# Edge network: mask and result read from PSUM, gradient parts formed during the last fetch, fetch of sums by source moved from group 22 to group 27

## The chip, the cores and the metric

The kernel runs on one core of a Trainium2 chip, as one launch. The metric is the device time of that core in microseconds, the median of the runs.

## The reference

A graph with 6250 nodes of 32 features and 106250 edges (50000 random edges in both directions and one loop per node, sorted by target) goes through four blocks, each added to its input after a layer norm and a relu:

- block 0: attention over the edges of each node with 4 heads of 8;
- block 1: five graph convolutions with graph norm;
- block 2: the gradient with respect to the node features of a scalar energy, which is where the change lies;
- block 3: mean of the neighbours and a linear layer with relu.

Block 2, cut to what matters:

```python
h   = segment_sum(w / denom[dst] * z[src], dst)          # attention of the block
h1  = segment_sum((h @ W_encK.T + b_encK)[src], dst)
K   = mlp3(h1, K_w0, K_b0, K_w1, K_b1, K_w2, K_b2)       # one row per node
ue  = (h @ W_p1.T + b_p1)[src] + (h @ W_p2.T + b_p2)[dst]
U   = mlp3(ue, U_w0, U_b0, U_w1, U_b1, U_w2, U_b2)       # one row per edge
H   = sum(segment_sum(K[src] * U, dst))
out = dHdx @ J.T - dHdx @ D.T
```

with mlp3(h) = relu(tanh(h w0' + b0) w1' + b1) w2' + b2. For the gradient each edge needs the hidden relu layer of U (its sums by source node give the gradient with respect to K) and the gradient at the first hidden layer, d = (1 - tanh^2) * ((mask * K') w1), where the mask says where the relu is above zero. d is summed by source node and by target node. All is float32.

## The kernel before, in words

Edges are laid out as 128 partitions of J = 832 edges. The three passes over the edges (`PASSES`: scores, umlp, dsum) each take 2 * IT = 26 steps of CJ = 32 edges per partition. Nodes are laid out as 128 partitions of NT = 50.

**The pass umlp** is the edge network. It goes in the order of source nodes. For step k (buffers alternate, b = k % 2):

- SyncE waits for `free{b}` (step k-2 is finished with the buffers), then loads K' and A' of the edges (`XK` into the one buffer `UX`, 2 MB) and the target's part (`A2E` into `UG2[b]`, 1 MB), the latter after GpSimd has stored it (`staged_kept`).
- ScalarE (`source_act`, L1965) turns `UX` into `UXP[b]`, by feature; `mask_act` (L1969, L1971) writes the mask of equal neighbours; `up_act` takes the tanh of four pieces (L1977), and for each of four groups of 8 edges copies the transposed piece out of PSUM (L1980) and writes the relu of the product from PSUM `psO` to `UM[b]` (L1982); `sums_act` turns the scanned `UM` to rows and stores them to `R[128]` (L1989, L1991). In the loop for step k its order is: `mask_act(k+1)`, four copies for the way down (L2003), `sums_act(k-1)`, `up_act(k+1)`, the store of d of step k to `DE` (L2009), `source_act(k+2)`.
- VectorE: `slope` = -tanh^2 into `UG2[b]` (L1737); four masks times K' into `UHB`, read from `UM[b]` and `UXP[b]` (L1741); `spread_step(k+1)`, which scans K' and A' along the edges (L575, L580, L582) and adds the target's part (L1729); four times d = (slope + 1) * the product from PSUM `DTURN` into `UDR[b]` (L1751); then `free{b}`; then a copy of d into the second half of `UM[b]` (L1756) and the scan of `UM[b]` by source (L575, L580, L582).
- TensorE: `up_pe` and `down_pe`, each four groups of four transposes (L2137) and eight matmul records (L2156 up, L2173 down), and in `up_pe` one bias matmul (L2151). `psO`, `psT` and `DTURN` have two banks each.

**GpSimd** issues all indirect DMAs, one after the other, each of 128 rows. Before and during the pass it fetches the target's part for 52 groups of 16 columns (L456, from `TB["a2"]`) and stores each group (L2264); the step k needs groups 2k and 2k+1. After that it reads d back, group by group (L2291, two groups ahead, needs the store of step c // 2), and puts it into the order of target nodes (L459, into `XD`, 52 groups of 16). After group c == 22 it runs `ends_pool("umlp")`: it waits for `carried` (pass umlp finished), fetches `joined`, waits for `join`, puts it back, and fetches the last row of each source node's run, 50 fetches, into `HD`. VectorE signals `join` in `ends_dve` only after `ahead_dve`, a stage of other work (block 2's attention weights for the way back, its inputs and outputs by DMA) that begins when the pass is over. VectorE signals `hd_made` when these 50 fetches are in.

**The way back through K**: TensorE turns `HD` (200 transposes, L717, in `to_features_pe`), three layers and `to_nodes_pe` give `GK`, and then `dense_pe("dh1")` multiplies 50 tiles of the adjacency (`cells_t`, 3.2 MB each, loaded by SyncE in `tiles_sp`, L635; TensorE L650). `amid_puts` paces these loads with the puts: tile t waits for put group 26 + t * 24 // 50.

**The pass dsum** starts after the last put: 26 steps that read `XD` (L2018), scan it (L580) and store it (L2035). Then `ends_pool("dsum")` fetches 50 times into `DD`; then `DD` is turned by feature into `DFM2` (L717, VectorE L1823), the result of dh1 is copied to `DH_FM` (L1826), and `to_nodes_pe("dhf")` (L699, L704) sums DFM1 * WD1, DFM2 * WD2 and DH_FM in PSUM for 50 node columns (VectorE L1831).

`made` is one counter for the marks of the list `MADE`, in its order.

## Time and profile before

| | us |
|---|---|
| median of 3 runs | 14670.95 |
| lowest and highest run | 14449.69, 14786.74 |
| the profiled execution, its own time | 14544.69 |
| its span | 14542.9 |
| TensorE, VectorE, ScalarE, GpSimd busy | 5652.3, 4618.9, 2839.2, 6340.1 |
| mean granted TensorE clock, share of full | 0.627 |

All durations are of the profiled execution. Times of day are microseconds from the start of its span. A row of a timeline gives the start, the duration, the engine, the line, what is written and read, how many instructions are merged in it, and in brackets the idle time before it and what ended it. PEld is the weight load of TensorE, ACTq and SPq the DMA issues of ScalarE and SyncE.

### The profile page before, as it was taken

The numbers are of one execution on the slowest core, as the hardware profiler recorded it, in microseconds if no ns is written. First come the engines' busy times: TensorE is split into PE (matmuls) and PEld (weight loads), VectorE is DVE, ScalarE is ACT, GpSimd is POOL, SyncE is SP. The second block draws the span as 40 slices with busy tenths as digits, with TensorE's granted clock in tenths as the row PEclk, the third lists the DMA queues.
The fourth block names the chain that finished last, engine by engine and source line by source line (L and its number), as shares of the span: only waits on it lengthen the run. The fifth ranks groups of instructions, "written<-read, shape, count | busy, mean of one in ns | idle before, by whom it ended". The sixth has DMA issues, their size and how long they took to land.

```text
span 14542.9 us, 89257 instructions
## 1 busy us (share of the span) xinstructions
PE 5652.3 (39%) x33607; PEld 2621.0 (18%) x33607; DVE 4618.9 (32%) x6086; ACT 2839.2 (20%) x2203; POOL 6340.1 (44%) x6251
## 2 busy tenths in 40 slices
PE   0000000046655743333347567644402300044975
PEld 0000000045541210000012112212302300012322
DVE  4565500034430010000000079703715750032870
ACT  0111000000000000000000079602513670022960
POOL 5555577755540057777740000115777806701000
PEclk5555555555557965555569788866656655566987
DMA  5444230067779931111139955585524593186988
GB/s 192 155 169 162 78 43 21 21 231 287 288 281 396 418 139 46 37 46 46 37 157 418 396 212 181 187 330 207 179 67 151 217 378 111 46 347 277 359 316 378
DMA packets 987471, 2910.75 MB, mean 200 GB/s; under 512 B 198168, under 2 KB 547467, under 8 KB 936824
## 3 DMA queue, kind: packets, MB, share of 16 engines
q1 hardware_dynamic: 753570, 2579.72, 46.4%
q0 software_dynamic: 213744, 171.38, 4.9%
q10 hardware_dynamic: 19814, 155.07, 2.6%
q8 instruction: 216, 3.54, 0.1%
q14 instruction: 127, 1.04, 0.0%
HBM read 2027.96 MB, written 877.74 MB: 200 GB/s over the span
## 4 chain that ended last, share of the span: by engine, by line
issue 28%; PE 17%; another core or an unknown queue 17%; DMA 16%; DVE 8%; ACT 5%; POOL 4%; DVEq 2%; ACTq 2%; SPq 0%; POOLq 0%
PE ps L650 10%; DMA arena<-cells_w 8%; DMA arena<-cells_t 4%; POOL arena L456 3%; DMA arena<-cells_c 2%; ACT arena L803 2%; ACTq L802 2%; PE ps L1066 2%; ACT arena L801 2%; PE ps L827 1%; DVE arena L955 1%; PE ps L1045 1%; ACT arena L1965 1%; DVEq L819 1%
## 5 line engine op out<-in xcount | busy, mean ns | idle before, releaser
L650 PE MATMUL ps<-arena 128*32 128x400 f32 (+2 forms) x12200 | 2664.9, 713 | 2786.1 <-issue 1589.1
L650 PEld LDWEIGHTS ps<-arena 128*32 128x32 f32 (+1 forms) x12200 | 718.5, 151 | 4726.6 <-issue 3285.6
L459 POOL DMA_INDIRECT cells_c<-arena x832 | 864.7, 1039 | 1179.8 <-DVEq L202 905.8
L827 PE MATMUL ps<-arena 128*33 128x400 f32 x6400 | 1167.6, 518 | 337.2 <-DVE arena L820 329.1
L668 DVE COPY carry<-ps 64x128 f32<-64x128 f32 (+1 forms) x5 | 1.5, 295 | 3950.0 <-PE ps L650 3950.0
L459 POOL DMA_INDIRECT sorted<-arena x832 | 805.6, 968 | 574.8 <-DVE arena L1027 299.6
L456 POOL DMA_INDIRECT arena<-t_kv,idx x832 | 801.3, 963 | 569.7 <-DMA idx<-in_src 316.3
L459 POOL DMA_INDIRECT xd<-arena x832 | 886.2, 1065 | 304.2 <-issue 298.5
L459 POOL DMA_INDIRECT cells_t<-arena x832 | 888.2, 1068 | 276.6 <-issue 276.6
L456 POOL DMA_INDIRECT arena<-t_a,arena x832 | 873.6, 1050 | 283.3 <-issue 283.3
L459 POOL DMA_INDIRECT cells_w<-arena x832 | 852.3, 1024 | 287.6 <-issue 287.6
L456 POOL DMA_INDIRECT ends_s<-upto_rows_s,last_s x1 | 1.0, 985 | 1915.4 <-DMA upto_rows_s<-upto_s 1915.4
L1045 PE MATMUL ps<-arena 128*128 128x150 bf16 (+3 forms) x1456 | 219.4, 291 | 1577.2 <-issue 935.0
L1343 ACT ACTIVATE norm_cols<-norm_cols 128x1 f32<-128x1 f32 x5 | 1.0, 203 | 4155.1 <-DVE norm_cols L1325 4155.1
L814 DVE TENSOR_TENSOR arena<-arena 128x1600 f32<-128x1600 f32 x332 | 604.3, 1820 | 97.2 <-ACT arena L805 44.1
L820 DVE SCALAR_TENSOR_TENSOR arena<-arena 128x1600 f32<-128x1600 f32 x332 | 606.1, 1826 | 26.2
L969 PE MATMUL ps<-arena 128*128 128x50 bf16 x832 | 72.4, 219 | 1378.4 <-DVE arena L957 877.0
L580 DVE TENSOR_TENSOR_SCAN arena<-ps,arena 128x512 f32<-128x512 f32 (+2 forms) x494 | 591.4, 1263 | 14.3 <-issue 7.2
L827 PEld LDWEIGHTS ps<-arena 128*33 128x33 f32 x6400 | 366.8, 114 | 1135.7 <-issue 676.3
L803 ACT ACTIVATE arena<-arena,half 128x1600 f32<-128x1600 f32 x332 | 541.0, 1629 | 23.2 <-issue 0.4
L717 PE MATMUL ps<-ident,arena 64*64 64x64 f32 x600 | 75.6, 284 | 1198.8 <-issue 1198.8
L1077 ACT COPY arena<-ps 128x200 f32<-128x200 f32 x208 | 67.8, 326 | 2358.7 <-remote 1840.9
(526 smaller groups left out, 9442.7 us busy)
## 6 DMA issues: line engine op xcount, KB each, us to landing
arena<-cells_w SPq DMA_DIRECT2D x250, 3200.0 KB
arena<-cells_c SPq DMA_DIRECT2D x100, 3200.0 KB
cells_w<-arena SPq DMA_DIRECT2D x50, 3200.0 KB
cells_c<-arena SPq DMA_DIRECT2D x50, 3200.0 KB
cells_t<-arena SPq DMA_DIRECT2D x50, 3200.0 KB
arena<-cells_c SPq DMA_DIRECT2D x100, 1600.0 KB
arena<-cells_t SPq DMA_DIRECT2D x100, 1600.0 KB
arena<-cells_t SPq DMA_DIRECT2D x50, 3200.0 KB
```

The costliest lines, as they stand in the source:

```text
L456: return pool.indirect_dma_start(dst, None, table, bass.IndirectOffsetOnAxis(ap=index, axis=0))
L459: return pool.indirect_dma_start(table, bass.IndirectOffsetOnAxis(ap=index, axis=0), source, None)
L580: dve.tensor_tensor_scan(to[:, piece], mask[:, 0:n * CJ], buf[:, piece], 0.0, ALU.mult, ALU.add)
L650: mm = pe.matmul(bank[base + k][g * f:(g + 1) * f, 0:m], rows_of, tile[:, g * width + at:g * width + at + m], start=first, stop=last, skip ...
L801: act.activation(groups_of(TANH[b]), piece_of(OTHER[phase], h), ACT.Tanh, bias=own[:, t:t + 1])
L802: act.drain()
L803: last = act.activation(EXPO[b], TANH[b], ACT.Exp, scale=0.5, bias=half[:])
L814: last = dve.tensor_tensor(groups_of(EXPO[b]), groups_of(EXPO[b]), piece_of(RING[p], h), ALU.mult)
L820: dve.scalar_tensor_tensor(TANH[b], TANH[b], -1.0, EXPO[b], ALU.add, ALU.mult).then_inc(S["weighed"], 1)
L827: last = pe.matmul(bank[4 * kind + 2 * h + c][64 * g:64 * g + 33, 0:400], own[:, t, :], moving[:, at:at + 400], start=t == 0, stop=t == NT ...
L1045: return pe.matmul(bank[4][:, a * NT:b * NT].rearrange("p (c h) -> p c h", h=NT), hot_lo[k % 2][:, i * P:(i + 1) * P], hot_hi[k % 2][:, i ...
L1066: pe.matmul(to[:, 0:NT], packT[k % 2][:, i * P:(i + 1) * P], snap[k % 2][:, i * NT:(i + 1) * NT], start=True, stop=True, skip_group_check= ...
```

## The change

Five things change.

1. VectorE reads the relu's argument for the mask from PSUM `psO` in place of the relu in `UM[b]`. `psO` comes free only after that read, so TensorE's `up_pe` waits for `umlp_slope` too.
2. VectorE no longer forms the slope. ScalarE takes the square of the tanh (`tanh_act`, one instruction over 2048 columns), the sign goes into the weights once (`down` times -1), and d = (tanh^2 - 1) * product.
3. VectorE writes d twice from PSUM, to `UDR[b]` and to the second half of `UM[b]`, in place of a write and a copy. `free{b}` and `umlp_taken` follow the second write.
4. ScalarE's `up_act` is split: groups 0 and 1 before the store of d and `source_act(k+2)`, groups 2 and 3 behind them.
5. Of the gradient, the parts DFM1 * WD1 and DH_FM are multiplied before `DD` has come, and DFM2 * WD2 is added after it; `dh_made` comes ahead of `dd_made`; `DD` is turned through banks 4 to 7. `ends_pool("umlp")` runs after group 27 in place of 22, and tile t of dh1 waits for put group 33 + t * 18 // 50.

```diff
@@ VectorE, umlp
+            down = weights[:, WAT["U1"][0]:WAT["U1"][0] + P]
+            dve.tensor_scalar(down, down, -1.0, None, ALU.mult)
...
-                dve.wait_ge(S["umlp_tanh"], UG * (k + 1))
-                dve.scalar_tensor_tensor(slope, rows(UT, 64), -1.0, rows(UT, 64), ALU.mult, ALU.mult)
                 for u in range(UG):
                     t = slice(8 * u, 8 * u + 8)
                     dve.wait_ge(S["umlp_relu"], UG * k + u + 1)
-                    dve.scalar_tensor_tensor(hb[:, t, :], turned(UM[b], 64)[:, t, :], 0.0, turned(UXP[b], 64)[:, t, :], ALU.is_gt,
+                    dve.scalar_tensor_tensor(hb[:, t, :], psO[u % 2].rearrange("p (j f) -> p j f", f=64), 0.0, turned(UXP[b], 64)[:, t, :], ALU.is_gt,
                                              ALU.mult).then_inc(S["umlp_slope"], 1)
...
                     dve.wait_ge(S["umlp_down"], UG * k + u + 1)
+                    dve.wait_ge(S["umlp_relu"], UG * k + u + 1)
                     if u == 0:
                         dve.wait_ge(S[f"d_kept{b}"], CREDIT + 16 * (k // 2))
-                    last = dve.scalar_tensor_tensor(dr[:, t, :], slope[:, t, :], 1.0, DTURN[u % 2].rearrange("p (j f) -> p j f", f=64),
-                                                    ALU.add, ALU.mult)
+                    for to in (dr, turned(UM[b], 64, 64)):
+                        last = dve.scalar_tensor_tensor(to[:, t, :], slope[:, t, :], -1.0, DTURN[u % 2].rearrange("p (j f) -> p j f", f=64),
+                                                        ALU.add, ALU.mult)
                     last.then_inc(S["umlp_taken"], 1)
                 dve.drain()
                 dve.sem_inc(S[f"free{b}"], 1)
-                dve.tensor_copy(turned(UM[b], 64, 64), dr)
-                dve.drain()
@@ VectorE, after pass dsum
+            await_dense(dve, "dh1")
+            for k in range(4):
+                dve.tensor_copy(DH_FM[:, 400 * k:400 * k + 400], bank[4 + k][:, 0:400])
+            ready(dve, "dh_made")
             await_ends(dve, "dsum")
             ready(dve, "dd_made")
...
-            await_dense(dve, "dh1")
-            for k in range(4):
-                dve.tensor_copy(DH_FM[:, 400 * k:400 * k + 400], bank[4 + k][:, 0:400])
-            ready(dve, "dh_made")
@@ ScalarE
-            def up_act(k):
+            def tanh_act(k):
                 for u in range(UG):
                     act.wait_ge(S["umlp_pre"], UG * k + u + 1)
                     piece = UT[:, 512 * u:512 * (u + 1)]
                     act.activation(piece, piece, ACT.Tanh).then_inc(S["umlp_tanh"], 1)
-                for u in range(UG):
+                act.drain()
+                act.activation(UG2[k % 2], UT, ACT.Square)
+
+            def up_act(k, groups):
+                for u in groups:
...
                 if k + 1 < 2 * IT:
-                    up_act(k + 1)
+                    tanh_act(k + 1)
+                    up_act(k + 1, range(2))
                 act.wait_ge(S["umlp_taken"], UG * (k + 1))
                 act.dma_start(by_edge(DE)[:, step(k), :], rows(UDR[b], 64)).then_inc(S[f"d_kept{b}"], 16)
                 if k + 2 < 2 * IT:
                     source_act(k + 2)
+                if k + 1 < 2 * IT:
+                    up_act(k + 1, range(2, UG))
@@ TensorE
                     if UG * k + v >= 2:
                         pe.wait_ge(S["umlp_relu"], UG * k + v - 1)
+                        pe.wait_ge(S["umlp_slope"], UG * k + v - 1)
...
             ends_pe(pe, "dsum", OD, 64, bank[3])
+            await_made(pe, "dh_made")
+            pe.wait_ge(S["scanned"], SCANNED["dsum"] + 2 * IT + 1)
+            gradient_of = lambda t, a: bank[t // 16][a, (t % 16) * 32:(t % 16 + 1) * 32]
+            for t in range(NT):
+                for g in range(2):
+                    a = slice(64 * g, 64 * g + 64)
+                    pe.matmul(gradient_of(t, a), DFM1[a, t::NT], WD1[a, :], start=t % 16 == 0, stop=False, skip_group_check=True)
+                for g in range(4):
+                    a = slice(32 * g, 32 * g + 32)
+                    pe.matmul(gradient_of(t, a), DH_FM[a, t::NT], small_ident(g), start=False, stop=True, skip_group_check=True)
             await_made(pe, "dd_made")
-            to_features_pe(pe, "DD", nodes(DD, 64), 4)
-            await_made(pe, "dh_made")
-            to_nodes_pe(pe, "dhf", DFM1, 64, 32, lambda c: WD1[64 * c:64 * c + 64, :], bank,
-                        more=((DFM2, 64, lambda c: WD2[64 * c:64 * c + 64, :]), (DH_FM, 32, small_ident)))
+            to_features_pe(pe, "DD", nodes(DD, 64), 4, 4)
+            pe.wait_ge(S["fm_taken"], STEP["dhf"])
+            for t in range(NT):
+                for g in range(2):
+                    a = slice(64 * g, 64 * g + 64)
+                    last = pe.matmul(gradient_of(t, a), DFM2[a, t::NT], WD2[a, :], start=False, stop=True, skip_group_check=True)
...
@@ GpSimd
-                if c == 22:
+                if c == 27:
                     ends_pool(pool, "umlp", OS, P, HD)
@@ SyncE
-                c = 26 + t * 24 // NT
+                c = 33 + t * 18 // NT
                 sp.wait_ge(S[f"given{c % STAGES}"], 256 * (c // STAGES + 1))
```

## Rows read from the trace of the kernel before

**Rows 1.** Page, part 4: the chain that ended last, by engine

```profile
issue 28%; PE 17%; another core or an unknown queue 17%; DMA 16%; DVE 8%; ACT 5%; POOL 4%; DVEq 2%; ACTq 2%; SPq 0%; POOLq 0%
```

**Rows 2.** Four stretches: length, busy time (instructions) by engine, TensorE clock, DMA share, GB/s

```profile
11099.75:11493.36 393.61, 188.73 (x998) 161.44 (x997) 345.66 (x340) 254.18 (x200) 317.27 (x267) 0.69 0.53 201
...
10560.00:11060.00 500.00, 42.89 (x170) 34.86 (x169) 59.45 (x58) 38.98 (x32) 360.35 (x382) 0.51 0.24 70
...
12111.00:12764.00 653.00, 57.86 (x276) 40.39 (x277) 8.23 (x8) 0.00 (x0) 465.74 (x492) 0.50 0.19 58
12764.00:13314.30 550.30, 284.23 (x2022) 90.52 (x2021) 186.34 (x170) 175.01 (x104) 1.01 (x2) 0.70 0.94 397
```

**Rows 3.** Timeline of SyncE: three loads of pass umlp, and the first load behind it

```profile
10077.49 0.32 SPq L2418 DMA_DIRECT2D arena<-xk  x1
...
11099.75 0.32 SPq L2418 DMA_DIRECT2D arena<-xk  x1
...
11493.36 0.32 SPq L2418 DMA_DIRECT2D arena<-xk  x1
...
11583.18 0.81 SPq L2394 DMA_DIRECT2D arena<-row_a_src  x2
```

**Rows 4.** Timeline of one step of pass umlp, all engines

```profile
11139.06 0.32 SPq L2418 DMA_DIRECT2D arena<-xk  x1
11139.13 1.98 DVE L1756 COPY arena<-arena 128x2048 f32<-128x2048 f32 x1
...
11144.65 0.62 ACT L1980 COPY packT<-ps 128x512 f32<-128x512 f32 x1
...
11149.22 1.03 ACT L1982 ACTIVATE arena<-ps 128x512 f32<-128x512 f32 x1 [1.25 <-PE ps L2156]
...
11151.58 2.29 DVE L1737 SCALAR_TENSOR_TENSOR arena<-arena 128x2048 f32<-128x2048 f32 x1
11152.77 7.36 ACT L1965 COPY arena<-arena 128x4096 f32<-128x4096 f32 x1 [2.51 <-DMA arena<-a_edges]
11153.79 4.38 DVE L1741 SCALAR_TENSOR_TENSOR arena<-arena 128x512 f32<-128x512 f32 x4
...
11160.53 0.19 ACT L1971 CAST first_same<-same_s 128x1 f32<-128x1 bf16 x1
...
11161.28 9.03 DVE L580 TENSOR_TENSOR_SCAN arena<-ps,arena 128x512 f32<-128x512 f32 x8
...
11170.74 3.85 DVE L1729 TENSOR_TENSOR arena<-arena 128x512 f32<-128x512 f32 x4
11174.51 1.28 DVE L1751 SCALAR_TENSOR_TENSOR arena<-arena,ps 128x512 f32<-128x512 f32 x2
...
...
11179.06 0.69 DVE L1751 SCALAR_TENSOR_TENSOR arena<-arena,ps 128x512 f32<-128x512 f32 x1 [1.02 <-PE ps L2173]
```

**Rows 5.** Timeline of GpSimd: puts, and the fetch of the sums by source

```profile
11079.26 1.02 POOL L459 DMA_INDIRECT xd<-arena  x1 [5.42 <-DMA arena<-d_edges]
...
11152.35 2.36 POOL L459 DMA_INDIRECT xd<-arena  x1 [0.30 <-issue]
11155.02 4.00 POOL L459 DMA_INDIRECT xd<-arena  x1 [0.30 <-issue]
...
11641.06 1.00 POOL L456 DMA_INDIRECT joined<-runs,join_s  x1 [0.30 <-issue]
...
12046.82 0.97 POOL L459 DMA_INDIRECT runs<-joined,join_s  x1 [404.76 <-DVEq L607]
...
12111.81 1.00 POOL L459 DMA_INDIRECT xd<-arena  x1 [0.30 <-issue]
...
12763.04 0.97 POOL L459 DMA_INDIRECT xd<-arena  x1 [0.43 <-issue]
```

**Rows 6.** Timeline of TensorE: one of the transposes that turn HD

```profile
12123.02 0.26 PE L717 MATMUL ps<-ident,arena 64*64 64x64 f32 x1 [2.53 <-issue]
```

**Rows 7.** Timeline of VectorE at the end of the gradient's sum

```profile
13428.17 0.69 DVE L1831 COPY arena<-ps 128x512 f32<-128x512 f32 x1 [13.02 <-PE ps L704]
```

More of the change, by code:

```diff
@@ L1995, in _ @@
             source_act(1)
-            up_act(0)
+            tanh_act(0)
+            up_act(0, range(UG))
             for k in range(2 * IT):
```

14 lines of the change are left out of this document (8 added, 6 removed).

## The prediction

> **What bounds the kernel now.** I read first the chain that ended last [rows 1]: no engine has more than 17% of it, and 28% is issue time, so the whole says little and each stretch has to be read by itself. The change touches what happens from the start of pass umlp (about 10,005) to the sum of the gradient (13,450).
>
> The stretches [rows 2] show four regimes. While pass umlp runs undisturbed (11,100 to 11,493), VectorE is busy 345.66 of 393.61 us, ScalarE 254.18, TensorE 188.73. From 10,560 to 11,060 all three nearly stand still: TensorE executes 170 matmuls in 500 us, one per 2.9 us. From 12,111 to 12,764 the same is seen with other work: the transposes of HD follow each other at 2.8 us (0.26 busy, 2.53 idle "issue") [rows 6]. I call this the crawl of TensorE. It is seen only while GpSimd streams indirect DMAs, starts at an arbitrary moment (about 10,485 in pass umlp) and ends when GpSimd pauses (11,067, end of the fetches; 12,764, end of the puts). Its cause is not in the trace. A step of umlp has 100 matmul records, so it takes some 280 us in the crawl, against 39.36 otherwise: ten loads of SyncE lie between 11,099.75 and 11,493.36 [rows 3]. The last stretch, 12,764 to 13,314, has the DMA engines busy at 0.94: dh1's 50 tiles and pass dsum share them.
>
> The consequence: GpSimd's program sets the frame. Fetches end at 11,067, puts start at 11,079 and reach the end of group 22 at 11,641; there GpSimd stands for 404.76 us, because `join` comes only after the pass's end (11,583) and the 462 us of the ahead stage [rows 3, 5]. Then 29 groups of puts take 12,111.81 to 12,764, 22.5 each. So the end of pass umlp is on the path, and so are the 29 groups behind it.
>
> **The step of umlp.** What closes the loop in [rows 4]: free (SyncE issues at 11,139.06), the 3 MB land and `source_act` starts 13.7 later (over ten steps 12.1 on the mean, partly because ScalarE's four groups end only at 11,150.25), 7.4 for `source_act`, 0.5 to the mask, 0.7 to the scan, 9.5 of scan with its ends, 3.9 of adding, 5.2 from the first d at 11,174.51 to the last at 11,179.75. With 12.1 for the landing this is 39.3, the measured period. VectorE's other work, 12.4 of copy, scan of sums and slope and 4.4 of masks, lies inside it: it ends at 11,158.17 and waits 2.6 for ScalarE's mask. So removing the slope (2.29), the copy (1.98) and part of the masks' 4.38 from VectorE shortens nothing by itself.
>
> What the change adds to this loop:
> - Groups 2 and 3 of `up_act(k+1)` now stand behind `source_act(k+2)`, and `mask_act(k+2)` behind them. Two groups take 5.6 (from the copy at 11,144.65 to the relu's end at 11,150.25) [rows 4], with the first hand-over 5.9. Queued behind them are the mask, and on VectorE masks 2 and 3, in front of `spread_step(k+2)`; the scan waits for both. Before, these groups were hidden in the landing time. Bounds: 0 (if VectorE were what ends last) and 8 (if a refused PSUM bank costs one more hand-over each). I take 5.9.
> - d is written twice. One write is 0.69 from PSUM, and a write with a stride costs no more than a dense one (the copy L1756 took 1.98 for 2048 columns, 0.97 ns a column). Four pairs: the first two back to back 2.8, the third waits for TensorE 2.15 after the first pair (as in rows 4), the fourth 1.7 later, end at 6.65 against 5.2. Plus 1.4; bounds 0.3 and 3.
> - The square on ScalarE, 2048 columns at about the 1 ns a column of its other passes, 1.9 us, lies in the time in which ScalarE waits for TensorE to finish the way down: nothing. Uncovered it would be 1.9 a step. TensorE's new wait for `umlp_slope` in groups 2 and 3 asks for masks 0 and 1, which VectorE has done 10 us after free, while ScalarE comes at 19.5: nothing.
>
> New period 39.4 + 5.9 + 1.4 + 0.4 = 47.1, bounds 39 and 51.
>
> **GpSimd alongside.** Puts that meet VectorE's slope and masks take 2.36 and 4.00 instead of 0.97 [rows 4, 5] (VectorE at 11,151.58 and 11,153.79): GpSimd's instruction ends when VectorE's two-operand instructions end. 23 groups from 11,079.26 to 11,641.06 took 24.4 each, against 22.5 in the quiet stretch and 21 undisturbed. Slope and masks account for 4.5 of the 6.7 us that a step costs GpSimd. Without the slope, and with the mask's argument in PSUM, I put a group at 22.5 in both phases. The Trainium skill, page "SBUF — State Buffer", section "Who interferes with whom", has the shared port pair of VectorE and GpSimd as an exclusive lock, but holds that two-input instructions contend only with GpSimd instructions that read SBUF, while descriptor generation needs the write side: by that only the removed copy would matter, a group would stay near 24, and the sum below would be 25 us higher. The rows speak for the lock being wider than that.
>
> **The sum, in the profiled execution.**
> 1. Fetches: I take the same pace and the same saving for the fetch groups; some 20 of them before 10,485 at 2.1 less each end them 42 us earlier, and the crawl with them. The pass loses 42/280 of a step by it: 42 - 7 = -35.
> 2. Steps: 12 remain after the load at 11,099.75 (26 loads, the one at 11,493.36 is the last and two steps are in flight). The new kernel is behind: free for step 0 comes at 10,077.49 [rows 3] before, 6 later after it, and (10,485 - 10,083)/47.1 = 8.5 steps are done when the crawl begins, against 9.7. 13.2 x 47.1 - 12 x 39.4 = +149.
> 3. The copy of the last step: -2. So the pass ends at 11,583 + 112 = 11,695.
> 4. Group 27 ends at 11,037 + 28 x 22.5 = 11,667, so GpSimd loses nothing by going on, and stands from there to 11,695 + 462 = 12,157. Behind it are 24 groups, not 29: -5 x 22.5 = -113. HD itself comes 112 later than before; that costs nothing as long as the crawl holds GK back until the puts end, as it did: GK was ready only at 12,809. The later pacing of dh1's tiles is then idle too.
> 5. Puts end at 12,764 + 112 - 113 = 12,763. dh1 and dsum, 550, are unchanged.
> 6. The parts formed early: a bank of 16 node columns took 13.7 [rows 7], 50 columns 42; one part in six of the records stays behind DD, so 35 could go, if TensorE runs at its normal pace beside GpSimd's 50 fetches (65 us). In the crawl only some 25 records would be done by then and nothing is gained. Between 0 and 35 I take 18.
>
> Total 112 - 113 - 18 = -19, so 14,525 for this execution. The median run of before is 126 us longer than it. If that is an earlier crawl, it leaves 126/39.4 = 3.2 steps more, each dearer by 7.7 (+25), and less of term 1 (+15 in all 40 with rounding): 14,671 - 19 + 40 = 14,692. Between the two readings I forecast **14,680**, no change that shows. Its own range is 14,510 to 14,810: a period of 39 turns step 2 into -5 (154 less), one of 51 with 13.8 steps into +231 (82 more), a group of 24 adds 25, the last term plus or minus 18, and the runs scatter over 337 us by themselves.
>
> **The rivals.**
> - *The crawl is rarer or ends sooner* (it might be set off by the collisions of VectorE and GpSimd, of which the change removes most; against it: it also starts at 12,111 with VectorE idle [rows 2, 6]). Without it in the second stretch, dh1 runs amid the puts and of the 550 some 200 go: 14,480. Without it in the pass as well, the pass ends at 10,083 + 25 x 47.1 = 11,260 and 10, `join` is ready at 11,732 instead of 12,157, and another 425 go: 14,055. As one case 14,300. Chance 0.17.
> - *ScalarE's order costs nothing and VectorE ends the loop*: VectorE's busy time per step falls from 34.6 to about 31. For it: VectorE is busy 88%. Against it: it waits for ScalarE's mask in each step. With a period of 36 and 10.9 steps left, step 2 becomes -81 instead of +149: 14,450. Chance 0.15.
> - *Slower: the crawl falls into the puts as well.* Place: TensorE between 11,037 and 11,667, where the longer pass lies beside GpSimd's stream for 100 us more and closer to it. Price: a step costs 280 - 47 = 233, until GpSimd has used up its lead of some 24 groups and stops for d; two steps, less the slack it leaves, are +300: 14,980. It turns the sign from the first half step on. Against it: no such time from 11,079 to 11,583. Chance 0.13.
> - The change does what it says for 0.55 in the forecast case.
>
> **Chances.** Two per cent, 293 us, is about what runs that scatter like these can tell from no change. Faster by more than that: 0.13 of the first rival and 0.04 of the rest, 0.17. Slower: 0.10, mostly the third. Same: 0.73. The range for 8 in 10 is 14,330 to 14,930.
>
> **What would show it.** Right: loads of SyncE in undisturbed umlp 46 to 48 us apart; ScalarE L1965 followed by two relus before the mask; no put over 3 us in the pass; GpSimd's wait for `join` of some 460 us, now after group 27; last put near 12,760. Wrong: a period below 42, matmuls of the dh1 stage before the last put, or 2.8 us per matmul between 11,080 and 11,600.

## The result, and the profile after

The changed kernel takes 15,151.66 us (median of 10 runs, 15,129 to 15,179), the one before in the same session 14,780.04 (10 runs, 14,449 to 14,835): ratio 1.0461, 95% interval 1.0430 to 1.0492. A ratio is formed here and below from the executions near each kernel's own fastest, and where those of the kernel before scatter it differs from the ratio of the medians, here 1.025. By either it is slower: its fastest execution lies 294 above the slowest of before. 14,680 and no change that shows was forecast. The profiled execution takes 15,171.5, its span is 15,169.7, against a span of 14,542.9 before.

Both kernels' scatter is part of the result: 50 us after, 385 before.

The loads of SyncE in pass umlp, answering to [rows 3]:

```profile
10022.97 0.32 SPq L2441 DMA_DIRECT2D arena<-xk  x1
10040.91 0.32 SPq L2441 DMA_DIRECT2D arena<-xk  x1
10246.49 0.32 SPq L2441 DMA_DIRECT2D arena<-xk  x1
10524.39 0.32 SPq L2441 DMA_DIRECT2D arena<-xk  x1
10787.59 0.32 SPq L2441 DMA_DIRECT2D arena<-xk  x1
11051.50 0.32 SPq L2441 DMA_DIRECT2D arena<-xk  x1
...
11249.05 0.32 SPq L2441 DMA_DIRECT2D arena<-xk  x1
...
11834.08 0.32 SPq L2441 DMA_DIRECT2D arena<-xk  x1
...
12037.04 0.32 SPq L2441 DMA_DIRECT2D arena<-xk  x1
12086.51 0.32 SPq L2441 DMA_DIRECT2D arena<-xk  x1
...
12335.75 0.79 SPq L2417 DMA_DIRECT2D arena<-row_a_src  x2
```

Every line but the last, which is the first load behind the pass, is a step. Three regimes are to be seen. Until the fetches end, steps are 205 to 278 us apart: TensorE crawls from the first step on, not from about 10,485, and only six loads stand before 11,100 (16 before the change). From 11,249 to 11,834, beside the puts, ten steps take 58.5 each. After that, with GpSimd standing, one takes 49.5 (the last seven, from 11,889.57 to 12,235.90). The pass ends at 12,335.75, 752.6 later than before.

TensorE in one of the first steps:

```profile
10090.68 1.91 PE L2145 MATMUL ps<-ident,arena 128*128 128x128 f32 x8
10122.94 2.08 PE L2182 MATMUL ps<-weights,arena 128*128 128x128 f32 x8 [30.35 <-issue]
...
10167.13 2.05 PE L2182 MATMUL ps<-weights,arena 128*128 128x128 f32 x8 [30.06 <-issue]
```

A group of eight matmuls waits 30 us for "issue", that is for nothing the profile knows. The windows of the changed kernel (length, busy time and instructions of TensorE, its weight loads, VectorE, ScalarE, GpSimd, the granted clock, DMA share, GB/s) answer to [rows 2]:

```profile
10120.00:10620.00 500.00, 46.30 (x184) 38.21 (x184) 58.70 (x63) 43.99 (x36) 350.29 (x379) 0.51 0.24 68
11260.00:11834.00 574.00, 218.36 (x978) 183.78 (x978) 327.02 (x350) 265.73 (x202) 322.86 (x332) 0.59 0.39 140
11840.00:12330.00 490.00, 193.37 (x989) 166.63 (x988) 326.61 (x351) 267.06 (x202) 0.00 (x0) 0.64 0.32 125
12880.00:13360.00 480.00, 39.95 (x153) 26.98 (x152) 5.59 (x5) 0.00 (x0) 341.87 (x362) 0.50 0.17 52
13411.00:13949.00 538.00, 281.00 (x1898) 85.02 (x1898) 181.48 (x168) 174.52 (x104) 1.55 (x2) 0.69 0.96 407
```

The first row is the crawl, 184 matmuls in 500 us, as it was at 10,560 before; the fourth is the second crawl, while HD is turned. In the second row VectorE is busy 57%, ScalarE 46%, DMA 39%: nothing is full, the steps are only slower. GpSimd's own queue shows why the puts do not run ahead:

```profile
11504.07 0.57 POOL L2314 DMA_DIRECT2D arena<-d_edges  x1 [18.03 <-DMA d_edges<-arena]
11525.00 0.58 POOL L2314 DMA_DIRECT2D arena<-d_edges  x1
11564.60 0.57 POOL L2314 DMA_DIRECT2D arena<-d_edges  x1 [17.43 <-DMA d_edges<-arena]
...
12335.99 0.99 POOL L456 DMA_INDIRECT joined<-runs,join_s  x1 [505.09 <-DVEq L600]
```

GpSimd does two groups of puts (21 us each) and then waits 18 us for the next d. The last line is group 27 done at about 11,830 and GpSimd standing for 505 us until the pass ends; behind it comes the wait for `join`.

**Where the 627 us are.** Span to span, 626.8: the end of the pass +752.6 (11,583.2 to 12,335.8); from there to the first tile of dh1 1,075.4 (12,335.75 to 13,411.10) against 1,193.4 before (to 12,776.57), -118.0; the 50 tiles of dh1 515.9 against 517.2, -1.3; from the last tile to the end 1,242.7 against 1,249.1, -6.4. Sum 626.9. All behind the pass came out as forecast (-118 for -113, and -6 for -18). The pass did not.

### The profile page after: what moved, and what is told of

The parts are those of the page before. It is cut to its first block, busy times and chain, and to the rows that moved or that the text cites. A ratio compares the mean times of both kernels' runs of the same rounds, so it can differ in the third digit from the quotient of the medians.

```text
span 15169.7 us, 89516 instructions
## 1 busy us (share of the span) xinstructions
PE 5719.7 (38%) x33607; PEld 2661.1 (18%) x33607; DVE 4591.7 (30%) x6139; ACT 2885.0 (19%) x2229; POOL 6194.9 (41%) x6251
## 4 chain that ended last, share of the span: by engine, by line
issue 27%; another core or an unknown queue 20%; PE 17%; DMA 16%; DVE 9%; ACT 6%; DVEq 2%; ACTq 2%; POOL 1%; SPq 0%; POOLq 0%
PE ps L650 9%; DMA arena<-cells_w 8%; DMA arena<-cells_t 3%; DMA arena<-cells_c 2%; ACT arena L803 2%; ACTq L802 2%; DMA arena<-a_edges 2%; PE ps L1066 2%; ACT arena L801 1%; PE ps L827 1%; ACT arena L1965 1%; DVE arena L580 1%; DVE arena L955 1%; PE ps L1045 1%
## 5 line engine op out<-in xcount | busy, mean ns | idle before, releaser
L459 POOL DMA_INDIRECT xd<-arena x832 | 817.8, 983 | 294.3 <-issue 291.1
L456 POOL DMA_INDIRECT arena<-t_a,arena x832 | 789.6, 949 | 322.3 <-issue 322.3
L2165 PE MATMUL ps<-weights,packT 128*128 128x128 f32 x832 | 190.3, 400 | 803.3 <-issue 447.4
```

The lines of the kernel that those rows point to most:

```text
L456: return pool.indirect_dma_start(dst, None, table, bass.IndirectOffsetOnAxis(ap=index, axis=0))
L459: return pool.indirect_dma_start(table, bass.IndirectOffsetOnAxis(ap=index, axis=0), source, None)
L2165: last = pe.matmul(psO[v % 2][:, i * P:(i + 1) * P], packT[v % 2][:, i * P:(i + 1) * P], weights[:, up:up + P], start=False, stop=True, sk ...
```

## Experiments

All ran with the kernel before beside them on the same chip. Its own times there matter: it took 14,871 (14,646 to 14,954) beside the first four, 14,872 (14,845 to 14,899) beside the next four, 14,570 (14,194 to 14,805) beside the four after these, 14,847 (14,660 to 15,018) and 14,847 (14,310 to 15,017) beside the last five. Medians and ranges are given with each ratio, since for a kernel whose crawl starts at an arbitrary moment the ratio is a poor measure, and none is given for some kernels. Where the kernel before had 14,872, all seven of its executions lie between 14,845 and 14,899: what scatters on one chip need not on another, and a small scatter of four executions is weak evidence by itself.

**1. The order of ScalarE alone taken back** (from the changed kernel)

```diff
                     tanh_act(k + 1)
-                    up_act(k + 1, range(2))
+                    up_act(k + 1, range(UG))
...
-                if k + 1 < 2 * IT:
-                    up_act(k + 1, range(2, UG))
```

> The changed kernel, with ScalarE doing all four groups of the way up before the store of d and source_act, as before. Theory A (the split of up_act is what lengthens the step and what starts the crawl, because TensorE stands 15 us for group 2 in the middle of its way up): the quiet step falls from 49.5 to 41 to 44 us, the crawl no longer begins in the first step, total 14,500 to 14,750. Theory B (the crawl's start has to do with the masks read from PSUM and TensorE's extra wait, not with the order): the quiet step shortens as well, but the crawl still begins at once, total 14,900 to 15,050.

15,145.37 us (15,133 to 15,171), ratio 1.0315 [1.0256, 1.0374]. Loads at 12,173.00 and 12,219.78 are 46.8 apart (49.5 with the order of the change), and the crawl stands from the first step (10,085, 10,282, 10,561). So the split order costs 2.7 a step, not 5.9, and does not bring the crawl.

**2. Group 27 alone** (from the kernel before)

```diff
-                if c == 22:
+                if c == 27:
                     ends_pool(pool, "umlp", OS, P, HD)
...
-                c = 26 + t * 24 // NT
+                c = 33 + t * 18 // NT
```

> The kernel before, with the sums by source fetched after group 27 and the later pacing of dh1 alone. If the term of the prediction holds (five groups of 22.5 fewer behind the wait for join): 70 to 113 us faster than before. Rival: the wait only moves and the later pacing of dh1 loses as much: no difference.

14,765.64 (14,608 to 14,914, 12 runs), ratio 1.0046 [1.0020, 1.0071]. In its trace the pass ends at 11,753.33 and dh1 starts at 12,835.78: 1,082.4, or 111.0 less than before. The step is worth what was forecast, in this trace as in the changed kernel's; this trace's pass ended 170 later by its crawl. The median is 106 under the 14,871 of before beside it, but both kernels scatter over some 300 and the ratio of the fastest points the other way, so the times alone do not show the gain.

**3. The early parts of the gradient alone** (from the kernel before; `to_features_pe` with a base, the order of `MADE` and the sum of the gradient as in the change)

> The kernel before, with the two parts of the gradient formed during the last fetch and nothing else. Prediction's term: 18 us faster, 0 to 35. If the crawl takes the 300 early matmuls, TensorE shows 2.8 us per matmul until the 50 fetches end and the gain is nil; a difference this small is read from the profile, from the last step of pass dsum to the start of the way back, 135 us before.

14,813.06 (14,588 to 14,870). From the last tile of dh1 to the end the trace has 1,242.6. Four traces with the early parts (changed kernel 1,242.7, runs 1, 3 and 7 with 1,244.2, 1,242.6 and 1,242.7) have a mean of 1,243.1, four without (before 1,249.1, runs 2, 4 and 5 with 1,254.2, 1,248.8 and 1,251.9) one of 1,251.0: -8, within the 0 to 35. With runs 6, 8 and 10 to 16 added, each of the seven traces with the early parts (1,238.8 to 1,244.3) lies below each of the ten without (1,248.4 to 1,255.8), and the means are 10 apart. (In runs 9 and 17 tiles of dh1 already run amid the puts, so this stretch is another one there.)

**4. Pauses of GpSimd, kernel before.** After every third group GpSimd waits until its own transfers have landed.

```diff
-                if c >= 1:
+                if c >= 1 and (c - 1) % 3 != 2:
                     keep(c - 1)
+                if c % 3 == 2 and c != 51:
+                    keep(c)
+                    pool.wait_ge(S[f"staged_kept{c % STAGES}"], 16 * (c // STAGES + 1))
...
+                if c % 3 == 2:
+                    pool.wait_ge(S[f"given{c % STAGES}"], 256 * (c // STAGES + 1))
```

> The kernel before, with a pause of GpSimd after every third group: in the fetches until the group is stored (about 5 us), in the puts until it has landed (about 2 us). If a pause of GpSimd ends the crawl (it ended at 11,067 and at 12,764, when GpSimd paused), the crawl never lasts longer than three groups, some 65 us, the pass ends near 11,250 in place of 11,583 and dh1 runs amid the puts: 14,000 to 14,350. If the crawl has another cause and the pauses only coincide with its end, the pauses cost 17 x 5 + 17 x 2 = 120 us and gain nothing: 14,700 to 14,900.

14,376.67 (14,318 to 14,392), ratio 0.9777 [0.9714, 0.9841]. The pass ends at 11,400.02. One pause of the fetches in its trace, and the 75 us before and behind it (columns as above):

```profile
10501.40 0.94 POOL L456 DMA_INDIRECT arena<-t_a,arena  x1 [0.30 <-issue]
10502.34 0.60 POOL L2264 DMA_DIRECT2D a_edges<-arena  x1
...
10507.33 1.01 POOL L456 DMA_INDIRECT arena<-t_a,arena  x1 [2.62 <-DMA a_edges<-arena]
```

```profile
10430.00:10505.00 75.00, 11.98 (x49) 10.35 (x49) 15.51 (x17) 19.10 (x12) 53.97 (x58) 0.52 0.30 94
10505.00:10580.00 75.00, 31.30 (x152) 26.10 (x153) 54.62 (x53) 39.72 (x33) 58.46 (x48) 0.64 0.49 175
```

49 matmuls before the pause, 152 behind it. The sharpest case stands in the second crawl of the same trace, where GpSimd stops after a put at 11,979.75 and goes on at 11,991.45; TensorE's transposes of HD:

```profile
11983.49 0.26 PE L717 MATMUL ps<-ident,arena 64*64 64x64 f32 x1 [2.54 <-issue]
...
11988.39 0.26 PE L717 MATMUL ps<-ident,arena 64*64 64x64 f32 x1 [1.84 <-issue]
11989.79 4.85 PE L717 MATMUL ps<-ident,arena 64*64 64x64 f32 x88 [1.14 <-issue]
```

Nine microseconds after the last put's end the 2.8 us apiece are over. This is shown for the kernel before: GpSimd's stream is a condition of the crawl, and breaking it up is worth 2 to 3%. The crawl comes back, though: behind 12,090 it stands again until 12,560, with puts paused for 1.5 us each, which did not end it.

**5. TensorE's new wait alone** (kernel before)

```diff
                         pe.wait_ge(S["umlp_relu"], UG * k + v - 1)
+                        pe.wait_ge(S["umlp_slope"], UG * k + v - 1)
```

> The kernel before with one line: TensorE's way up also waits for the masks of two groups earlier (umlp_slope). Masks, slope and d are formed as before. Theory W (that wait is what harms: TensorE and ScalarE then stand until VectorE's scan of the sums is over, some 10 us in the middle of the way up): quiet step 45 to 47 us in place of 39.4, the crawl begins in the first steps, total near the changed kernel, 15,000 to 15,200. Theory P (reading PSUM on VectorE harms, not the wait): quiet step below 42, crawl as before, total 14,700 to 14,900.

15,059.41 (15,047 to 15,097), ratio 1.0128 [1.0110, 1.0147], 187 over the median beside it. One line accounts for half of the loss by itself: quiet steps of 49.2, also beside the puts (18 from 11,154.10 to 12,038.95). Its crawl is from the first steps (10,170, 10,450, 10,718), but the kernel before beside it lay at 14,845 to 14,899 in each execution, where run 16 will show such a crawl to lie; the 187 are then 19 steps at 9.8. One of the quiet steps, in the timeline of TensorE and ScalarE:

```profile
11454.87 0.60 PE L2137 MATMUL ps<-ident,arena 128*128 128x128 f32 x4
11465.94 0.59 PE L2152 MATMUL ps<-bias_parts,ones_bf 128*128 128x512 bf16 x1 [10.46 <-DVE arena L1741]
```

```profile
11468.26 1.02 ACT L1982 ACTIVATE arena<-ps 128x512 f32<-128x512 f32 x1 [11.72 <-PE ps L2157]
...
11471.88 1.06 ACT L1982 ACTIVATE arena<-ps 128x512 f32<-128x512 f32 x1 [2.16 <-PE ps L2157]
...
11472.73 7.10 ACT L1965 COPY arena<-arena 128x4096 f32<-128x4096 f32 x1
```

free was given at 11,450.2. TensorE has to wait until VectorE has scanned the sums and written masks 0 and 1; only then do ScalarE's relus 2 and 3 come, and behind them `source_act`, 22.5 after free instead of 13.7 [rows 4]. ScalarE had been early, not late: the wait holds it.

**6. Square on ScalarE and d written twice, masks from SBUF, no wait, order of before**

```diff
-                    last = dve.scalar_tensor_tensor(dr[:, t, :], slope[:, t, :], 1.0, DTURN[u % 2]..., ALU.add, ALU.mult)
+                    for to in (dr, turned(UM[b], 64, 64)):
+                        last = dve.scalar_tensor_tensor(to[:, t, :], slope[:, t, :], -1.0, DTURN[u % 2]..., ALU.add, ALU.mult)
...
-                dve.tensor_copy(turned(UM[b], 64, 64), dr)
...
+                act.activation(UG2[k % 2], UT, ACT.Square)
```

> The kernel before with the square on ScalarE and d written twice from PSUM; masks from SBUF, no new wait, ScalarE's order as before. By the step of the prediction: a quiet step 1.4 us longer (40.8), by the profile; against it GpSimd is held up less. Total within 60 us of before. If the square or the second write is what starts the crawl in the first step: over 15,000.

15,151.16 (15,130 to 15,168), ratio 1.0185 [1.0169, 1.0202]. Its quiet steps are the surprise: nine of them from 11,771.41 to 12,125.52, 39.3 each, the period of before. Neither the square nor the second write costs a step anything. Yet the crawl stands from the first step, and beside the puts one step takes 140 and the next eight 57.

**7. The pauses of run 4 (fetches only) in the changed kernel**

> The changed kernel with GpSimd's pause after every third group of the fetches. Theory: the crawl from the first step on is most of the loss, the longer step the rest. Then the crawl is cut to short stretches and the pass takes 26 steps of 49.5 and some more, end near 11,450, and the total 14,400 to 14,600: still slower than the paused kernel before (14,377), by the 10 us a step that the loop is longer, less what the later fetch of the sums hides. If the crawl comes back at once after each pause, the pass ends past 11,900 and the total is over 14,800.

15,171.65 (15,133 to 15,193), ratio 1.0197 [1.0177, 1.0216]. Nothing gained: two steps ran, then 270 us apiece as before. A pause of 6 us here lets a single group of eight matmuls through (at 10,410.73 behind the pause from 10,401.64 to 10,406.64), and the next waits 31.55 again. So a pause of this length does not always end the crawl.

**8. Kernel before with fetch pauses, group 27 and the early gradient parts**

> The kernel before with the pauses in the fetches, without those in the puts, and with two parts of the change: the sums by source after group 27, and the gradient parts formed during the last fetch. Expected of the pauses 14,380 as in the run with both kinds; the pauses in the puts ended no crawl there, so leaving them out gives some 20 us; the fetch after group 27 gives at most 100, and the early parts 0 to 35: 14,230 to 14,380. Rival: with the pass's end near 11,400, join is ready when group 27 is done or earlier, and the later fetch gains nothing: 14,340 to 14,400.

14,226.22 (14,214 to 14,254), ratio 0.9567 [0.9551, 0.9583]. It beats both kernels. The pass ends at 11,326.09. The second crawl remains until the puts end, and dh1 starts at 12,455.26.

**9. Run 8, and GpSimd does not go on to group 28 before GK is made**

```diff
                 if c == 27:
                     ends_pool(pool, "umlp", OS, P, HD)
+                    await_made(pool, "gk_made")
```

> Previous best (fetch pauses, group 27, early gradient parts) and one wait: after fetching the ends of pass umlp GpSimd does not go on with group 28 of the puts until VectorE has GK (gk_made). Aim: no second crawl while HD is turned and GK is formed. Theory A (the crawl only needs GpSimd's stream, TensorE in a quiet stretch runs through the node work in some 150 us; afterwards dh1's 50 tiles run amid the 24 groups of puts without a crawl): the puts end some 120 us later than there, but dh1 (516 us of tiles) lies beside them, so the last tile is issued some 300 us earlier than 12,973, total near 13,930. Theory B (the crawl falls on dh1's matmuls as it fell on GK's): the tiles get only a few per 100 us until the puts end; the puts end some 120 us later than before and dh1 behind them, total near 14,320, slower than the previous best by 100 and still faster than the original.

14,140.92 (14,105 to 14,156), against a median of 14,570.14 of before beside it; ratio 0.9932 [0.9897, 0.9967], formed from the few executions of before near its fastest there, 14,194. The lowest times of the study: its trace has the last tile of dh1 at 12,880.6, run 8 at 12,973.3. Without the stream, TensorE turned HD and formed GK in under 200 us; then the crawl fell on dh1's matmuls, as theory B has it, 140 of them in 360 us (second row). But a few tiles came through, the rest lay close behind the puts, and so the version is faster than run 8 by its last tile, not slower by 100:

```profile
11735.00:11935.00 200.00, 46.42 (x696) 34.39 (x696) 57.68 (x58) 23.98 (x16) 97.96 (x104) 0.58 0.45 151
12100.00:12460.00 360.00, 103.64 (x140) 16.08 (x140) 1.04 (x1) 2.84 (x3) 259.46 (x273) 0.50 0.26 91
```

**10 and 11. The halves of run 6.** The square on ScalarE alone, with the copy of d left in:

> Original kernel with one edit in the step of umlp: the square of the tanh is formed by ScalarE instead of VectorE (d written once, copied as before). Together with the next run it splits the edit (square and d twice) that had the crawl from its first step. Theory A (any change of the umlp step moves the onset of the crawl, by the moment at which TensorE stands still beside GpSimd): crawl from the first steps, pass ends near 12,150 to 12,200, total near 15,100. Theory B (only a longer hold of the PSUM banks or more work between TensorE's groups, the second write or the wait, sets it off): crawl begins at some moment after 10,400, pass ends between 11,400 and 11,850, total 14,450 to 14,850.

14,688.56 (14,579 to 14,832), ratio 1.0233 [1.0099, 1.0367] beside a before of 14,570 (14,194 to 14,805): the scatter of before. Its profiled execution has an early crawl (10,104, 10,280, 10,560) and then, beside the puts, steps of 39.0 (11,085.32 to 11,787.29, 18 of them). So the trouble of run 6 beside the puts does not come from the square.

d written twice alone, the slope still VectorE's:

> Original kernel with the other half: d written twice, the copy left out, the slope still from VectorE. Theory A (any change moves the onset): crawl from the first steps, total near 15,100. Theory B (the second write, which keeps the PSUM bank of d longer and makes TensorE's gap before the third group longer, sets it off): the same, while the square alone leaves it late. Theory C (neither half alone, only both): crawl late here and there, total 14,450 to 14,850.

15,016.61 (14,999 to 15,048), ratio 1.0537 [1.0450, 1.0624]. Crawl from the first steps in all four executions, judging by their 49 us of scatter, and steps beside the puts of 137, 90 and then 50: the second write alone brings the trouble of run 6. Neither the wait (run 5) nor the square (run 10) does.

**12. The changed kernel with a pause after every group of the fetches**

> The changed kernel with GpSimd pausing after every group of its fetches (16 indirect DMAs), not every third. Theory A (the crawl of the changed kernel comes back within the first 20 us after a pause because TensorE's own pattern sets it off): still some 280 us per two or three steps, pass end near 12,200 to 12,300, total near 15,100. Theory B (a pause frees TensorE for the group that it is in, and more pauses free it more often): loads every 50 to 100 us during the fetches, pass end before 11,900, total below 14,800.

14,631.48 (14,630 to 14,636), ratio 1.0266 [1.0192, 1.0339] beside 14,570; 520 less than the changed kernel had in its own session. Two steps and the pauses about them, in SyncE's and GpSimd's timelines:

```profile
10544.58 0.32 SPq L2444 DMA_DIRECT2D arena<-xk  x1
...
10597.21 0.32 SPq L2444 DMA_DIRECT2D arena<-xk  x1
```

```profile
10507.74 0.58 POOL L2287 DMA_DIRECT2D a_edges<-arena  x1 [3.24 <-DMA arena<-t_a,arena]
10512.87 0.97 POOL L456 DMA_INDIRECT arena<-t_a,arena  x1 [4.56 <-DMA a_edges<-arena]
...
10534.35 0.58 POOL L2287 DMA_DIRECT2D a_edges<-arena  x1 [1.70 <-DMA arena<-t_a,arena]
10537.54 0.97 POOL L456 DMA_INDIRECT arena<-t_a,arena  x1 [2.61 <-DMA a_edges<-arena]
```

The 23 steps from 10,017.84 to 11,235.15 are 51 to 62 us apart, none crawls. Theory B holds: run 7 had too few pauses for this kernel. What is left is the puts, where there is none: the last load is at 11,235.15 and the pass ends 561 later, at 11,796.28. From 11,240 to 11,765 TensorE executes 191 matmuls: the crawl stands there through the last two steps of the pass.

**13 to 15. Is it the length of TensorE's standstill?** Both the wait and the second write make TensorE's longest gap in a quiet step longer (8.4 to 9.6 us before; 9.4 to 10.3 with d twice; 10.2 to 10.9 with the wait, over five steps each). Run 13, changed kernel, fills it by computing group 1 of the way down five times:

```diff
-                    for i in range(4):
+                    for i in [0, 1, 2, 3] * (5 if v == 1 else 1):
                         last = pe.matmul(DTURN[v % 2]...
```

> The changed kernel; on the way down TensorE computes group 1 of each step five times over instead of once (16 more matmuls of the same result), in the time in which it would wait for VectorE's writes of d. Its longest standstill in a quiet step was 10.3 to 10.9 us; filled so it is some 4 there, and the longest left is some 9, as in the original. Theory A (the standstill of TensorE beside GpSimd's stream brings on the crawl, and that of the changed kernel is long enough to bring it on in every step): the crawl no longer begins in the first step, steps beside GpSimd take 49 to 52 us, pass end between 11,500 and 11,950, total 14,450 to 14,900. Theory B (the standstill is a symptom; something else of the longer hold of the PSUM banks, or the share of TensorE's time, brings it on): crawl from the first steps; each crawled step holds 16 more instructions of 2.8 us, 45 us more, so loads some 320 us apart, total 15,150 to 15,250.

15,362.94 (15,327 to 15,372), ratio 1.0348 [1.0307, 1.0388]: crawl from the first step, loads 350 apart, though its longest gap in a quiet step is 8.5 to 9.4 now. Run 14, the same four times in the kernel before:

> The original kernel with the same filling, four times over instead of once (12 more matmuls a step), in a standstill of 8.8 to 9.6 us. Theory A: the crawl begins later than in the original or not at all in the fetches; without any the pass ends near 11,090 and the total is 14,200 or less, with less scatter. Theory B: as the original, 14,450 to 14,850, with an onset at an arbitrary moment.

15,112.38 (15,047 to 15,152), ratio 1.0186 [1.0141, 1.0231]: now this kernel too crawls from its first steps (10,188, 10,536, 10,862), with gaps of 5.5 to 7.0. Run 15, one number in the kernel before, so that TensorE stands 0.7 us longer (`(2 if v == 2 else v - 1)` in its wait for `umlp_taken`):

> The original kernel with one number changed: before group 2 of the way down TensorE waits for VectorE's second write of d instead of its first, which is one write (0.7 us) later; no instruction is added, no operand moved. Its longest standstill grows from 8.8 to 9.6 us to 9.5 to 10.3. Theory A (length of the standstill decides): crawl from the first steps and in the steps beside the puts, total 14,950 to 15,100, as with d written twice. Theory B (0.7 us of waiting is nothing, the extra SBUF writes or operations of VectorE were what mattered there): onset late as in the original, total 14,450 to 14,850.

14,887.44 (14,321 to 15,043): the scatter of an arbitrary onset, as before, though the traced execution has its crawl from the first steps (10,152, 10,431, 10,701). My theory of the standstill fell on all three: with a shorter gap, though with 12 or 16 matmuls more a step, it was worse, and a longer one moved the median by 41 inside the scatter.

**16. Only instructions.** Each wait of TensorE in the step written twice (7 lines in `turn`, `up_pe` and `down_pe`); the profile counts 89,774 instructions against 89,257, some 20 more a step, and no more work.

> The original kernel with every wait of TensorE in the step of umlp written twice, the second on the same value and so already satisfied: some 28 more instructions a step for TensorE's sequencer, no more work and no longer standstill. Theory C (the crawl has to do with the supply of TensorE's instructions: in five of the six traces of the kernel before and its near relatives the later crawl begins within 3 us of a 16 KB packet of the instruction queue, and more instructions per step bring it on sooner, as the filling did): crawl from the first steps, total 14,950 to 15,150 with little scatter. Theory D (only what TensorE executes or how long it waits counts): onset at an arbitrary moment, 14,450 to 14,900 with the scatter of the original.

14,876.88 (14,867 to 14,886), while the kernel before beside it ran from 14,310 to 15,017. The crawl is from the first steps (10,131, 10,316, 10,594), and the scatter is 19 us instead of 707; but beside the puts 18 steps take 707.09, 39.3 each, and the total stays under the 14,950 that I gave. This points to instructions that only have to be fetched and decoded as what settles the onset; it does not show it. There are four executions, and on the chip of runs 5 to 8 the kernel before lay at this same level in all seven without them. Theory C may be right in this and was wrong in the total, for the trouble beside the puts did not come with it.

**17. Run 9 with a pause after every second group**

> The best version so far (fetch pauses, group 27, early gradient parts, GpSimd waits for GK) with a pause after every second group of the fetches instead of every third. If the pauses end each crawl and more of them end it sooner: pass umlp loses at most 50 us to it, its end near 11,200 instead of 11,270, and since join and the ends follow it, total 14,070 to 14,120. If the pauses themselves hold GpSimd up (some 8 more of 4 us each) and it becomes the one that is late: 14,140 to 14,200.

14,218.25 (14,201 to 14,227). Steps are 39 to 72 apart and the pass ends at 11,307.38, not at 11,270: no gain over every third group in this kernel.

## Why the prediction was wrong

**The regimes, the frame, the terms behind the pass**: right. The stalls between 12,111 and 12,764 and their end with the puts came again (12,872 to 13,389); group 27 gave 118 in the changed kernel and 111 alone, for 113; dh1 and dsum 516 as before; the gradient parts some 8, for 18.

**Step 1, the fetches**: right in size, by luck. The pass begins 17.7 later (first load 10,022.97 for 10,005.28) and the fetches end at about 11,046 for 11,067, 39 shorter for 42. But run 16, in which VectorE's operands are those of before, has the same: 1,021.5 from its first load to the end of its last fetch, the changed kernel 1,021.1, the kernel before 1,062.5. It is the earlier crawl that shortens the fetches, since VectorE stands in it and holds nothing up. GpSimd's instructions in the pass have smaller means too. The view groups them by line, for the changed kernel from 10,005 to 11,834:

```profile
L456 POOL DMA_INDIRECT arena<-t_a,arena x736 | 698.8, 949 | 293.1 <-issue 293.1
L459 POOL DMA_INDIRECT xd<-arena x448 | 445.6, 995 | 139.5 <-issue 136.2 <-DMA arena<-d_edges 3.3
```

Before they were 1,064 and 1,188 ns; in run 16 a fetch took 977 as well. What the operands do is seen one by one, from 10,005 to the end of the pass or of group 27. Before, 55 of the indirect DMAs lay mostly beside VectorE's masks (L1741) and took 71.6 us in all beyond 0.97 each; beside the slope (L1737) 43 took 30.3, beside the copy (L1756) 26 took 35.9. In the changed kernel, with the masks' argument in PSUM, 57 beside the masks took 0.1. So the two-operand instructions of VectorE on SBUF did hold GpSimd's indirect DMAs, and the copy did too, as the prediction has it from the Trainium skill's page "SBUF — State Buffer", section "Who interferes with whom". That page has two-input instructions contend with GpSimd instructions that read SBUF. An indirect DMA does read its row numbers from there (the second `arena` in `arena<-t_a,arena`), so the rows need not contradict the page as the prediction says they do; no run separates the two readings.

**Step 2, the loop**: right in sum, wrong in its parts. 49.5 measured, 47.1 forecast, bounds 39 to 51. The order of ScalarE costs 2.7 (run 1) and not 5.9; d twice and the square 0 (run 6) and not 1.4; and the wait, which I put at nothing, makes a step 49.2 all alone (run 5). The sentence that failed is "which VectorE has done 10 us after free, while ScalarE comes at 19.5": in the new order ScalarE is indeed late, but what the wait really ends is TensorE's and ScalarE's lead. Before, their groups 2 and 3 ended 11 after free, in the landing time; a PSUM bank that VectorE has to read cannot be given back before VectorE has come past its scan. The price of a PSUM bank is the time at which its last reader comes.

**Step 2, the onset**: this is the step that failed. "(10,485 - 10,083)/47.1 = 8.5 steps are done when the crawl begins" keeps the moment of one execution of before and gives it to another kernel. In the changed kernel it is the first step, in its trace and, by a scatter of 50 us, in each execution: 22 steps are left when the fetches end, not 13. In the kernel before it differs from execution to execution. Why the change moves it is not shown. From the runs I estimate the parts of the +752.6 so:
- crawl from the first step with an otherwise unchanged loop: run 16's pass ends at 11,915.3, +332;
- the longer loop: 22 steps at 10.2 more, +224;
- beside the puts 9 more than that in ten steps, +90, and one step of 145 (11,104 to 11,249), +95; by runs 5, 10 and 11 this comes with the second write of d.

Together 741 of 752.6.

**The rival "slower"**: it happened, at the place that it names, though not by its price. "Against it: no such time from 11,079 to 11,583" was true of before, and is true of runs 5, 10, 15 and 16; with d written twice (run 11: 137, 90, 50) it is not, and with both kinds of filling steps there are longer too (run 14 up to 62, run 13 some 70). The pass no longer ran ahead of the puts: GpSimd came up with d and took turns with it, which is the 18 us wait above. I gave it 0.13, and two steps of the crawl; the larger part came from ahead of the puts, for which I had no case at all. The rival "the crawl is rarer" was my only thought on how the change might move the crawl, and it had the wrong sign. The 126 us between the profiled execution and the median, which I read as an earlier crawl, should have warned me: many executions of before lie near 14,877, the level of a crawl from the first step.

**Steps 3 to 6** hold; group 27 ends at 11,830 and not at 11,667, which costs nothing, as GpSimd stands for 505 behind it. Against the level of 14,877 the changed kernel loses 275; the parts give 283: +409 for the loop and the puts, -118, -8.

## What to carry to other kernels

Where idle time stands as "issue" and its length does not belong to any wait, it belongs to the engine and the program: don't carry the moment at which it began in one trace over to a changed kernel, and take the scatter of the times as part of the evidence (50 us against 385 said more than the medians), and compare it with the kernel before on the same chip. Ask of each PSUM bank who reads it last and when that engine gets there; moving one reader from SBUF to PSUM can hold up two other engines. And when a GpSimd stream of indirect DMAs starves TensorE, try a short wait of GpSimd for its own transfers: it cost a few microseconds each and gave 2 to 3% by itself in the kernel before, and more than 3% in the changed one with one after each group (medians of two sessions), where one after every third gave nothing.

## What was not expected of the hardware

The crawl may be tied to the supply of TensorE's instructions. The profile lists queues for instructions, here of the changed kernel:

```profile
q8 instruction: 216, 3.54, 0.1%
q14 instruction: 129, 1.06, 0.0%
```

The packets of q8 are 16 KB, one about each undisturbed step of umlp. In the kernel before the second crawl begins like this:

```profile
12113.23 2.40 PE L717 MATMUL ps<-ident,arena 64*64 64x64 f32 x40 [529.23 <-issue]
12116.72 0.26 PE L717 MATMUL ps<-ident,arena 64*64 64x64 f32 x1 [1.09 <-issue]
12120.23 0.26 PE L717 MATMUL ps<-ident,arena 64*64 64x64 f32 x1 [3.25 <-issue]
12123.02 0.26 PE L717 MATMUL ps<-ident,arena 64*64 64x64 f32 x1 [2.53 <-issue]
```

Forty matmuls run in 2.4 us, then one each 2.8; and within that pause a packet of q8 lands (the DMA view of 12,113 to 12,117 has it: `q8 instruction: 1`). The packet is not what sets it off. The changed kernel, whose nearest packets lie over 500 us before and 106 after:

```profile
12858.92 2.50 PE L717 MATMUL ps<-ident,arena 64*64 64x64 f32 x41 [522.36 <-issue]
12864.98 0.26 PE L717 MATMUL ps<-ident,arena 64*64 64x64 f32 x1 [3.56 <-issue]
12867.77 0.26 PE L717 MATMUL ps<-ident,arena 64*64 64x64 f32 x1 [2.52 <-issue]
```

Everywhere TensorE comes from a long rest there, and the first gap of over 3 us (3.4 to 3.9) stands behind the 41st transpose in all nineteen traces. In ten of the seventeen in which HD is turned beside GpSimd's puts a packet of q8 starts within 3 us of the first transpose, in one 3.9 us behind it, and in six the next one is over 100 us away: it makes no difference. In runs 9 and 17 GpSimd is silent there. The gap comes all the same, and then TensorE runs at full pace after one or two more single matmuls:

```profile
11930.20 2.50 PE L717 MATMUL ps<-ident,arena 64*64 64x64 f32 x41 [621.99 <-DVEq L202]
11935.75 0.26 PE L717 MATMUL ps<-ident,arena 64*64 64x64 f32 x1 [3.05 <-issue]
11936.46 3.81 PE L717 MATMUL ps<-ident,arena 64*64 64x64 f32 x66 [0.46 <-issue]
```

These rows are of run 17. So the second crawl has no arbitrary onset: it stands from a fixed place in the program behind the rest, and GpSimd's stream decides whether it goes on. A gap at a fixed count of instructions, and run 16, fit a supply of instructions that GpSimd's stream slows down; I take that for the likeliest cause. It isn't shown: the packets keep coming in the crawl, one per 256 instructions, each taking about 1 us, and why one instruction then takes 2.8 us is in no view. Open is also why steps beside the puts grow to 57 with d written twice, and stay at 39 with the doubled waits.
